# Scores between the two mixes that follow a pair, and eight products ahead of all others

### Which function is being tuned?

```python
def cond(x, subjects, weights, biases):             # y
    w, b = weights[subjects], biases[subjects]      # (32, 64, 64), (32, 1, 64)
    return jnp.einsum('bct,bcd->bdt', x, w) + jnp.transpose(b, (0, 2, 1))

def ffn(input, weight, bias, centroids, assignments):
    y = input.reshape(-1, 1024)                     # 2048 rows
    dots = jax.nn.softmax(y @ centroids.T / 0.1, axis=-1)   # 64 clusters
    hits = dots > 0.01
    query_sel, cluster_sel = jnp.any(hits, axis=1), jnp.any(hits, axis=0)
    row_sel = cluster_sel[assignments]
    dense = y @ weight.T + bias                     # (2048, 1024)
    return jnp.where(query_sel[:, None] & row_sel[None, :], dense, 0.0)

out = x + ffn(cond(x, ...), ...)
```

### What does the change do?

- In the front loop, the scores of pair 0 are made before the mix of tile 4, and then the loop runs mix 2m, turn pair m-2, mix 2m+1, score pair m-1.
- The list of products begins with P1 and P2 of the pairs 6, 7, 0 and 1; the steady part then runs P6, P5, P7 of pair s, P1 of s+2, P4, P3 of s, P2 of s+2. The lists of VectorE's, ScalarE's, GpSimd's and the transfers' steps follow it.
- Three places of 128x512 float32 (`more`, 6 KB per partition) take the re-loaded x of the blocks C11 and C12, so these loads no longer wait for the last mix, and P1's results have four places in place of two.
- The weight splits of VectorE and the roundings of ScalarE are spread between other steps.

```diff
--- before.py
+++ after.py
@@ -32,12 +32,11 @@
 
 
 PAIR_ORDER = [6, 7, 0, 1, 2, 3, 4, 5]
-PRODUCTS = [("P1", 6), ("P2", 6), ("P1", 7), ("P2", 7)]
+PRODUCTS = [(p, s) for s in (6, 7, 0, 1) for p in ("P1", "P2")]
 PRODUCTS += [(p, s) for p in ("P6", "P5", "P7", "P4", "P3") for s in (6, 7)]
-PRODUCTS += [("P1", 0), ("P2", 0), ("P6", 0), ("P5", 0), ("P7", 0)]
-for _s in (1, 2, 3, 4):
-    PRODUCTS += [("P1", _s), ("P4", _s - 1), ("P3", _s - 1), ("P2", _s), ("P6", _s), ("P5", _s), ("P7", _s)]
-PRODUCTS += [("P1", 5), ("P2", 5), ("P4", 4), ("P6", 5), ("P3", 4), ("P7", 5), ("P5", 5), ("P4", 5), ("P3", 5)]
+for _s in (0, 1, 2, 3):
+    PRODUCTS += [("P6", _s), ("P5", _s), ("P7", _s), ("P1", _s + 2), ("P4", _s), ("P3", _s), ("P2", _s + 2)]
+PRODUCTS += [(p, 4) for p in ("P6", "P5", "P7", "P4", "P3")] + [(p, 5) for p in ("P6", "P7", "P5", "P4", "P3")]
 AT = {product: n for n, product in enumerate(PRODUCTS)}
 
 
...
@@ -139,6 +139,7 @@
         mix_w = sb("mix_w", [P, TILES, P], F32)
         cond_bias = sb("cond_bias", [P, R], F32)
         s1_keep = sb("s1_keep", [P, 2, HC, P], F32)
+        more = sb("more", [P, 3, BANK], F32)
         scores_t = sb("scores_t", [P, 2 * P], F32)
         scores = sb("scores", [P, 2, K], F32)
         prob = sb("prob", [P, 2, K], F32)
@@ -183,9 +184,7 @@
 
         def home(block, s):
 
-            if (block, s) == ("C12", PAIR_ORDER[1]):
-                return flat(s1_keep[:, 1, :, :])
-            return {"C11": late[:, 2, :], "C12": late[:, 3, :],
+            return {"C11": more[:, 0, :], "C12": more[:, 2 if s == PAIR_ORDER[1] else 1, :],
                     "C22": flat(y_half(2 * s + 1, 1)), "C21": flat(y_half(2 * s, 1))}[block]
 
         def rows_of(block, s):
@@ -285,20 +284,13 @@
                     sp.wait_ge(left_lo, SPLIT_AT[product] + 1)
 
             def load_c11(s):
-
-                if s == PAIR_ORDER[0]:
-                    sp.wait_ge(mixed, TILES)
-                else:
+                if s != PAIR_ORDER[0]:
                     sp.wait_ge(stored["C11"], 16 * PAIR_ORDER.index(s))
                 load_again("C11", s)
 
...
...
@@ -417,11 +406,12 @@
 
             pool.wait_ge(y_lo_odd, PAIRS - 1)
             combine(6)
-            lower_left(("P6", 6))
+            lower_left(("P1", 0))
+            lower_left(("P2", 0))
             pool.wait_ge(y_lo_odd, PAIRS)
             combine(7)
 
-            for product in SPLITS[1:]:
+            for product in SPLITS[2:]:
                 if product[0] == "P6" and product[1] < 6:
                     combine(product[1])
                 lower_left(product)
@@ -478,11 +468,6 @@
                 if i == 11:
                     act.wait_ge(w_loaded["B21"], 16)
                     round_w("B21")
-            scores_from_psum(6)
-            exponentials(6)
-            scores_from_psum(7)
-            exponentials(7)
-
             def upper_left(product):
                 p, s = product
                 n = PAIR_ORDER.index(s)
@@ -493,26 +478,31 @@
                     act.wait_ge(product_done, FREED_BY[product] + 1)
                 act.activation(left_parts(product)[0], left_source(product), ACT.Copy).then_inc(left_hi, 1)
 
-            for product in SPLITS:
-                if product == ("P6", 6):
-
-                    act.wait_ge(w_diff["T4"], 2)
-                    act.wait_ge(w_split["B21"], 2)
-                    round_w("T2")
-                if product == ("P5", 6):
-                    act.wait_ge(w_diff["T1"], 2)
-                    act.wait_ge(w_split["B11"], 2)
-                    round_w("T1")
-                if product == ("P7", 6):
-                    act.wait_ge(w_diff["T3"], 2)
-                    act.wait_ge(counted, 1)
-                    act.wait_ge(spread, 2)
-                    round_w("T3")
-                if product == ("P4", 7):
-                    act.wait_ge(product_done, AT["P2", 7] + 1)
-                    act.wait_ge(w_diff["T4"], 2)
-                    round_w("T4")
-                    round_w("B22")
+            scores_from_psum(6)
+            upper_left(("P1", 0))
+            exponentials(6)
+            scores_from_psum(7)
+            upper_left(("P2", 0))
+            exponentials(7)
+            upper_left(("P1", 1))
+
+            act.wait_ge(w_diff["T4"], 2)
+            act.wait_ge(w_split["B21"], 2)
+            round_w("T2")
+            upper_left(("P2", 1))
+            act.wait_ge(w_diff["T1"], 2)
+            act.wait_ge(w_split["B11"], 2)
+            round_w("T1")
+            upper_left(("P6", 6))
+            act.wait_ge(w_diff["T3"], 2)
+            act.wait_ge(spread, 2)
+            round_w("T3")
+            upper_left(("P6", 7))
+            act.wait_ge(product_done, AT["P2", 7] + 1)
+            round_w("T4")
+            upper_left(("P5", 6))
+            round_w("B22")
+            for product in SPLITS[SPLIT_AT["P5", 6] + 1:]:
                 upper_left(product)
 
         @block.vector
@@ -638,9 +628,9 @@
 
             def take_e1(s):
                 n = PAIR_ORDER.index(s)
-                if n >= 2:
-
-                    dve.wait_ge(taken, TAKEN_AT["C12", PAIR_ORDER[n - 2]])
+                if n >= 4:
+
+                    dve.wait_ge(taken, TAKEN_AT["C12", PAIR_ORDER[n - 4]])
                 dve.tensor_tensor(e1_of(s), product_of("P1", s), ffn_bias[:, 0:BANK], ALU.add).then_inc(taken, 1)
 
             def take_ev(s):
@@ -694,78 +684,78 @@
             dve.wait_ge(ffn_b_loaded, 16)
             dve.wait_ge(mixed, TILES)
             take_e1(6)
+            centre(6)
             dve.tensor_tensor(ffn_bias[:, BANK:2 * BANK], ffn_bias[:, BANK:2 * BANK], ffn_bias[:, 0:BANK],
                               ALU.subtract).then_inc(bias_diff, 1)
-            centre(6)
+            find_hits(6)
             diff_w("T3", "B22", "B12", 0)
-            find_hits(6)
+            centre(7)
             diff_w("T3", "B22", "B12", 1)
-            centre(7)
-            split_w("T2", 0)
             find_hits(7)
-            split_w("T2", 1)
             dve.wait_ge(hits_ready, PAIRS)
             dve.tensor_reduce(query_bits[:, :], hits[:, :, :], AX.X, ALU.max, negate=True).then_inc(masks_ready, 1)
+            sum_c11(6)
             take_e1(7)
-            sum_c11(6)
+            split_w("T2", 0)
             dve.wait_ge(counted, 1)
             dve.tensor_scalar(hit_any[:, :], ps_score_t[0:K, 0:1].to_broadcast([K, P]), 0.0, None, ALU.is_gt).then_inc(any_ready, 1)
-            split_w("T1", 0)
             sum_c11(7)
+            split_w("T2", 1)
             for h, bank in enumerate((ps_score, ps_score_t)):
                 dve.wait_ge(spread, h + 1)
                 dve.tensor_scalar(row_bits[:, h * BANK:(h + 1) * BANK], bank[:, :], 0.0, -1.0,
                                   ALU.is_gt, ALU.mult).then_inc(masks_ready, 1)
+            dve.wait_ge(masks_ready, 3)
+            finish_c11(6)
+            take_e1(0)
+            sum_c11(0)
+            split_w("T1", 0)
+            finish_c11(7)
             split_w("T1", 1)
-            dve.wait_ge(masks_ready, 3)
+            take_e1(1)
+            split_w("T3", 0)
+            finish_c11(0)
+            sum_c11(1)
+            split_w("T3", 1)
             take_ev(6)
-            finish_c11(6)
-            split_w("T3", 0)
+            split_w("T4", 0)
+            finish_c11(1)
             take_ev(7)
-            split_w("T3", 1)
+            split_w("T4", 1)
             dve.wait_ge(bias_diff, 1)
             take_w5(6)
-            split_w("T4", 0)
+            split_w("B22", 0)
             take_w5(7)
-            split_w("T4", 1)
-            finish_c11(7)
+            split_w("B22", 1)
             take_eu(6)
             sum_c22(6)
-            split_w("B22", 0)
             take_eu(7)
+            finish_c22(6)
             sum_c22(7)
-            split_w("B22", 1)
-            finish_c22(6)
             finish_c21(6)
             finish_c22(7)
             finish_c21(7)
             finish_c12(6)
             finish_c12(7)
-            take_e1(0)
-            sum_c11(0)
-            finish_c11(0)
-            take_ev(0)
-            take_w5(0)
-            take_eu(0)
-            sum_c22(0)
-            for s in (1, 2, 3, 4):
-                take_e1(s)
-                finish_c22(s - 1)
-                finish_c21(s - 1)
-                finish_c12(s - 1)
-                sum_c11(s)
-                finish_c11(s)
+            for s in (0, 1, 2, 3):
                 take_ev(s)
                 take_w5(s)
                 take_eu(s)
                 sum_c22(s)
-            take_e1(5)
+                take_e1(s + 2)
+                finish_c22(s)
+                finish_c21(s)
+                finish_c12(s)
+                sum_c11(s + 2)
+                finish_c11(s + 2)
+            take_ev(4)
+            take_w5(4)
+            take_eu(4)
+            sum_c22(4)
             finish_c22(4)
-            sum_c11(5)
-            finish_c11(5)
             finish_c21(4)
```

(54 more changed lines are left out.)

### Where does the old version spend its time?

One profiled execution on the slowest core, in us unless ns is written; L12 is line 12 of the kernel. 1 busy time (PEld: TensorE's weight loads), 2 busy tenths in 40 slices (PEclk: granted clock), 3 DMA queues, 4 the chain that ended last, 5 costly groups with the idle time before them and its releaser, 6 DMA issues.

```text
span 253.5 us, 3185 instructions
## 1 busy us (share of the span) xinstructions
PE 217.7 (86%) x1124; PEld 185.2 (73%) x1124; DVE 187.7 (74%) x250; ACT 72.1 (28%) x111; POOL 140.9 (56%) x101
## 2 busy tenths in 40 slices
PE   6886886687697277886999999999999999999990
PEld 6866886687686155665888888888888888888890
DVE  7364267659599978799899699479479479477675
ACT  2271245425440050935113103113113113212000
POOL 1451213311329309855379579679679679698400
PEclk9797999887999869999999999999999999999997
DMA  4799899600021000011424362332342332223352
GB/s 133 242 300 382 307 330 328 217 6 0 3 83 41 0 3 0 1 46 65 139 84 140 110 211 83 124 124 83 126 125 83 123 128 83 83 83 108 132 179 83
DMA packets 17040, 31.17 MB, mean 123 GB/s; under 512 B 4160, under 2 KB 4416, under 8 KB 17024
## 3 DMA queue, kind: packets, MB, share of 16 engines
q1 hardware_dynamic: 16704, 30.42, 35.2%
q10 hardware_dynamic: 320, 0.54, 0.7%
HBM read 22.57 MB, written 8.39 MB: 122 GB/s over the span
## 4 chain that ended last, share of the span: by engine, by line
PE 63%; DVE 16%; issue 9%; DMA 4%; SPq 4%; POOL 2%; ACT 2%; DVEq 0%; ACTq 0%
PE bank L863 48%; PE bank L799 10%; PE ps_score_t L818 4%; DMA y_all<-x_dram 3%; DVE t_lo L566 2%; SPq L253 2%; DVE t_raw L576 1%; DVE y_all L546 1%; DVE y_lo L373 1%; ACT t_hi L457 1%; DMA subj_i<-subjects_dram 1%; DVE b_raw L576 1%; DVE b_lo L566 1%; POOL s_keep L410 1%; DVE bank L622 1%
## 5 line engine op out<-in xcount | busy, mean ns | idle before, releaser
L397 POOL TENSOR_TENSOR y_lo<-y_all,y_hi 128x512 fp32r<-128x512 f32 x43 | 57.9, 1355 | 41.4 <-ACT y_hi L494 41.4
L494 ACT ACTIVATE y_hi<-y_all 128x512 fp32r<-128x512 f32 x43 | 27.1, 632 | 102.0 <-PE bank L863 57.8
L863 PE MATMUL bank<-t_hi,y_hi 128*128 128x512 f32 x128 | 50.2, 393 | 3.9 <-DVE mix_w L626 2.0
L799 PE MATMUL bank<-mix_w,y_all 128*128 128x128 f32 x256 | 37.1, 307 | 15.4 <-issue 12.3
L863 PE MATMUL bank<-t_lo,y_hi 128*128 128x512 f32 x128 | 49.9, 389 | 0.0
L863 PE MATMUL bank<-t_hi,y_lo 128*128 128x512 f32 x128 | 49.8, 389 | 0.0
L799 PEld LDWEIGHTS bank<-mix_w,y_all 128*128 128x128 f32 x256 | 34.9, 219 | 17.8 <-issue 17.8
L373 POOL TENSOR_TENSOR y_lo<-y_all,y_hi 128x1024 fp32r<-128x1024 f32 x8 | 18.9, 2357 | 48.3 <-ACT y_hi L438 48.3
L863 PE MATMUL bank<-b_hi,y_hi 128*128 128x512 f32 (+1 forms) x96 | 37.9, 395 | 0.0
L863 PE MATMUL bank<-b_lo,y_hi 128*128 128x512 f32 (+1 forms) x96 | 37.6, 392 | 0.0
L863 PE MATMUL bank<-b_hi,y_lo 128*128 128x512 f32 (+1 forms) x96 | 37.4, 390 | 0.0
(11 more groups left out here) (88 smaller groups left out, 303.5 us busy)
## 6 DMA issues: line engine op xcount, KB each, us to landing
y_all<-x_dram SPq DMA_DIRECT2D x15, 512.0 KB, 6.1
y_all<-x_dram SPq DMA_DIRECT2D x18, 256.0 KB, 2.9
b_raw<-ffn_w_dram SPq DMA_DIRECT2D x4, 1024.0 KB, 7.0
out_dram<-y_all SPq DMA_DIRECT2D x16, 256.0 KB, 2.0
mix_w<-x_dram SPq DMA_DIRECT2D x15, 256.0 KB, 3.4
out_dram<-mix_w SPq DMA_DIRECT2D x14, 256.0 KB, 2.0
mix_w<-cond_w_dram SPq DMA_DIRECT2D x32, 16.0 KB, 3.9
cond_bias<-ffn_b_dram SPq DMA_DIRECT2D x1, 512.0 KB, 4.9
```

Source lines behind the costliest of these rows:

```text
L397: pool.tensor_tensor(lo, left_source(product), hi.bitcast(F32), ALU.subtract).then_inc(left_lo, 1)
L494: act.activation(left_parts(product)[0], left_source(product), ACT.Copy).then_inc(left_hi, 1)
L799: mm = pe.matmul(mix_banks[i % 2][c // HC][:, (c % HC) * P:(c % HC + 1) * P], x_tile(i)[:, c * P:(c + 1) * P], mix_w[:, i, :], start=True, ...
L863: mm = pe.matmul(bank[:, columns], a[:, c, :], b[:, c, columns], start=(c == 0 and m == 0), stop=(c == HC - 1 and m == 2))
```

### How fast was the old version?

| | |
|---|---|
| time, 3 runs | median 255.55 us (252.97 to 256.42) |
| profiled execution | 255.35 us, span 253.5 us, mean granted clock 0.954 |
| busy in the span | TensorE 217.7 us (86%), VectorE 187.7 (74%), GpSimd 140.9 (56%), ScalarE 72.1 (28%) |
| TensorE busy from 145 to 200 us | 55.00 of 55 us |
| TensorE, longest idle time | 5.6 us before the turn at 89.61 us, behind ScalarE's copy of scores |
| TensorE in the loop, by the chain | mix 1.79 us, turn 0.22, idle 2.08, mix 2.02; one turn at 38.49 us, the next at 46.50 |
| TensorE, one wait for x | 3.1 us |
| VectorE, idle ahead of the centring | 14.9 us in 5 waits for the turned scores |
| VectorE, one piece | two evictions 1.28 us, centring 0.42 and 0.29, hits 0.28 and 0.29, low half of a tile 1.22 |
| VectorE, steps on product blocks | about 0.7 us each |
| transfers | 30 to 40 us at 0.99 of the DMA engines' time, 40 to 50 at 0.78, 50 to 60 at 0.02 |

### What was predicted before the run?

No engine was full in the front loop before; afterwards VectorE was to hold rounds with weight work, and TensorE stayed gapless from 145 to 200 us. Sum: 255.5 - 14.5 - 3 = 238 us, range 232 to 246.

### Faster or slower?

Change in run time: -5.6%.

The changed kernel takes 240.67 us (median of 4 runs, 240.21 to 241.38), the kernel before 255.22 us (252.97 to 256.42). The ratio is 0.9442, 95% interval 0.9372 to 0.9512. In the later batch of the experiments, three of seven runs of the kernel before fell into a slower state of the chip (257.58 to 260.72 us) and are left out of the times compared here.

What follows compares the result with a forecast made beforehand.

Steps and rivals of the forecast that it cites:

- the two gains it added up: Front loop and stretch behind the last turn: 14.5 us and 3 us to come off 255.5 us.
- The round of the loop: Mix and score loop: TensorE's 2.08 us idle time goes, its round falling from 8.03 to 5.7 us.
- rounds with a weight step: Front loop: VectorE holds these rounds at 7.4 us, from evictions, centring, weight split, hits and low half.
- The 1 or 2 us that it allowed for loads: Front loop: loads running to nearly 50 us can cost 1 or 2 of the 15 us gained.
- The end of the loop: VectorE's last low half ends near 64 us instead of 79.0, after six rounds from about 21 us plus some 7 us.
- the last round: Final counted round of the front loop: 6.5 us, with a contended subtraction.
- the other side's story: P5 to P3: VectorE-GpSimd contention delays weight splits, TensorE gives back 15 us; 253 us, chance of within 2% 0.04.
- The last turn was held as before: Behind the front loop: VectorE's four differences, 7.88 us, still hold the last turn of scores.
- Behind the turn: After the last turn: TensorE lost 3.55 and 1.97 us; eight early-weight products ahead of P6 should save 3 us.

### Why was the prediction right in its direction and range, and which terms were off?

The main cause: about 10 of the 15.1 us of span come from the order of scores, turns and mixes in the front loop. With that order changed alone, the last turn of scores started at 79.70 us in place of 89.61, the rest of the kernel stayed at 163.9 us, and the time was 246.11 us against 255.7 on the same chip. The other 5 us come from the new list of products: alone it left the last turn where it was (90.30 us) and cut the rest to 158.9 us. The forecast was 238 us (232 to 246), measured were 240.67. That it came so near is in part luck: of the two gains it added up, the one in front was 9.7 us where it had 14.5, and the one behind the last turn was 5.4 us where it had 3.

**The round of the loop: the mechanism held.** The prediction said that TensorE's 2.08 us idle time a round goes away. It does, because each pair is now scored and turned two mixes sooner, while VectorE's place for centring it, between two evictions, stayed. Before, five mixes of the loop waited 2.08 us each; after the change none does. In place of that wait TensorE waits for low halves (3.9 us in three waits ahead of scores, each ending 0.1 us behind VectorE's low half) and for copied scores (up to 2.3 us ahead of a turn; that copy stood on ScalarE behind two roundings of a weight block, 1.99 us from 48.56 us on). VectorE's waits for the turned scores, 14.9 us before, are gone as well. It was also right that rounds with a weight step are held by VectorE afterwards: it was busy 43.85 of the 46.06 us from 22.81 to 68.87. The 1 or 2 us that it allowed for loads came too: TensorE waited 0.21 and 0.96 us for the weights of two mixes, and the chain that ended last goes through such a load until 27.60 us.

**The end of the loop: a slip of arithmetic and two wrong terms.** The prediction counted six rounds from 21 us, and 7 us more until VectorE's last low half ends. Its terms add up to 69.7 us, yet it wrote 64; with the sum done right it would have forecast about 244 us. Measured were 68.87 us, so the gain of this stretch was 10.1 us where it forecast 15. That its terms come near is luck, because two were off against each other. What comes on top of the rounds was 1.8 us (VectorE's rounds begin at 22.81 us and follow each other up to the last low half), not 7. And the rounds took 6.92, 6.07, 8.63, 8.60, 8.63 and 7.2 us: those with weight steps cost 1.2 us more each than the 7.4 us forecast.

**Contention was priced in the last round and in the other side's story, but not in the three rounds with weight steps.** In the last round it was there before the change too (7.24 us from 71.77 us on, 7.2 after it). The three rounds are long because VectorE's pairs of 128x1024 subtractions took 3.05, 3.98 and 4.00 us in place of 2.35. Before, VectorE waited for scores between the even tile and these steps, so that GpSimd's subtraction of that tile had ended each time when they began, by 0.1 us; with the wait gone, both run together. With GpSimd's subtraction of these three tiles nearly left out, all three steps took 2.35 us again, a round took 6.97 us, the loop ended 4.2 us earlier and the kernel took 237.18 us. So the forecast's 7.4 us were 0.4 too long for a round without contention, and contention put 1.6 us on top. GpSimd itself was hardly slower beside VectorE (2.36 to 2.41 us against 2.35), and VectorE's additions out of PSUM kept their 1.28 us for two (from 46.28 us, with GpSimd at work from 46.88). In the last of the three cases the trace shows how it went: GpSimd ran from 55.48 to 57.86 us; VectorE's pair was on record from 56.08 to 60.08, that is, 2.2 us from the end of GpSimd's instruction, which is about the time of the pair alone.

The Trainium skill, SBUF — State Buffer, section "SBUF: two separate sides", states this as an exclusive lock and not as shared bandwidth: a VectorE instruction with two SBUF inputs and a GpSimd instruction that reads SBUF fight for one pair of ports, and "the other fully blocks" until the first has ended. The trace agrees, by the 3.98 and 4.00 us steps and by the PSUM additions that didn't change.

**Most of the gain comes once, and a part of it is the granted clock.** The first centring moved from 30.72 to 24.02 us, 6.7 us, since the scores of the first pair no longer stand behind the fifth and sixth mix. A part of it isn't the order: these two mixes took 5.44 us before, with a granted clock of 0.68 from 20 to 25 us, and 3.81 us at 1.00 with the new list alone, where the first centring came at 29.45 us. From there to the end of the last low half it took 44.85 us in place of 48.29, only 3.4 us less in five rounds. Two of those rounds gained 1.1 and 2.0 us and two gained 1.0 us each, with contention in them, and the last one lost 1.7 us, for it had no wait to lose before (72.96 - 65.98 = 6.98 us). The prediction reckoned in rounds and didn't see this split; it follows from the timelines and wasn't tried by itself.

The two gains of 1.0 us are there only because these rounds were long before the change: 9.6 us, where a round at full clock took 8.03. TensorE, busy 7.13 of the 10 us from 40 to 50, was granted a clock of 0.50 from 50 to 52 us and 0.62 from 58.5 to 62, and the mixes there took 3.45 and 2.90 us in place of 2.02, the scores behind them 2.10 and 2.60 in place of 1.92, all on the chain that ended last. In the two rounds together that is about 3.2 us, an estimate from these rows. With the old loop under the new list of products it came again (mixes of 3.09 and 2.51 us in the same two rounds). In the changed kernel the clock fell too, to 0.83 from 50 to 60 us, but VectorE held these rounds, and the chain there doesn't pass through TensorE. Against the 8.03 us of full clock the changed rounds of 8.60 and 8.63 us are no gain at all. What the clock is worth in the 9.7 us wasn't tried by itself.

**The last turn was held as before: right.** It came 10.60 us behind the end of the last low half before (79.01 to 89.61) and 11.07 us after (68.87 to 79.94); VectorE's four differences took 7.88 and 8.95 us. With the centring put ahead of two of them, the turn came at 75.17 us, but the kernel took 241.7 us, no less than the changed kernel. TensorE then waited 4.59 us for the hits. So the turn was the first thing to wait for this work of VectorE, and not the only one.

**Behind the turn: right in kind, too small in size.** The prediction had 3 us here, out of 5.5 us that TensorE lost from 95 to 130 us. Measured were 5.4 us: idle time fell from 5.9 to 1.6 us, and the other 1.2 us are shorter busy time (151.96 to 150.80 us for the same 680 matmuls). This goes with a granted clock of 0.71 in place of 0.64 in the first 5.4 us behind the turn and 0.89 in place of 0.82 in the tail. The waits for a weight split (1.5 us), for the hits (0.9), for the column of hits (1.1) and for the addition that finishes a block and frees its bank (2.0) all went, in the kernel with the new list alone too. The addition hadn't waited for the x that is loaded again: VectorE had no idle time from 103.16 us up to it, at 118.38. What fits is that eight products, some 22 us, now stand in front of the first one that needs a late split, and one product more in front of the count of the hits; the parts of the list weren't tried one by one. VectorE, busy 19.14 of the 20 us from 95 us on, kept up. That late splits of the weights would take the gain back, the strongest case for the other side, didn't happen: no wait of TensorE for one is left, and contention cost the three weight steps of the loop 4.0 us, not 15.

### What carries over to other kernels?

When a consumer of TensorE's results stands in line between two evictions, make those results one round earlier, and count the gain of the shorter pipeline once and the removed waits round by round. Before you price an engine's rounds without its waits, look at what another engine did in those waits: two engines that took turns will collide when the waits go. Look at the granted clock of those rounds as well: two of the rounds here were long by the clock, and not by the wait alone. If an engine holds several points of a stretch, moving one of them forward gives nothing until its total work falls.

### What did the runs show that was not expected?

- VectorE's 128x1024 subtractions of two SBUF operands, 2.35 us a pair, took up to 4.00 us in the loop beside GpSimd's, while the one of GpSimd took 2.38 us. The profile counts the blocked time as busy: VectorE's busy time rose from 187.7 to 196.7 us for the same 250 instructions, and 4.0 us of that are these three pairs.
- An operation as small as the hits of a pair (128x128) took 1.47 to 1.65 us in place of 0.29 where GpSimd was at work on an even tile: the one on record from 33.26 to 34.75 us ended just behind GpSimd's, 32.19 to 34.59. In the kernel before, one of the loop's hits took so long (1.67 us).
